# Attention scores as two 64-row tiles over four head blocks, queries placed by quarter on GpSimd, and filler matmuls at stage borders

**Profiler page.** One profiled execution on the slowest core, in us unless ns is written; L12 is line 12 of the kernel. 1 busy time (PEld: TensorE's weight loads), 2 busy tenths in 40 slices (PEclk: granted clock), 3 DMA queues, 4 the chain that ended last, 5 costly groups with the idle time before them and its releaser, 6 DMA issues. The chain is left out here.

```text
span 646.2 us, 11064 instructions; the slowest of 8 cores (637.0 to 646.2 us)
## 1 busy us (share of the span) xinstructions
PE 577.4 (89%) x4446; PEld 407.3 (63%) x4446; DVE 397.1 (61%) x710; ACT 332.0 (51%) x563; POOL 195.4 (30%) x165
## 2 busy tenths in 40 slices
PE   5899999947899999989899998798899997888997
PEld 2677777726666666767656564365478873554774
DVE  1655555678677677777157865799876721434454
ACT  3267677843677666775355616200033614455755
POOL 1345678650001000000015524122352103351653
PEclk9799999979999999999899999899996998799999
DMA  8900000002112211120000005000000000200000
GB/s 220 312 15 2 0 2 0 1 10 50 25 35 41 50 27 38 37 35 1 1 1 2 1 2 196 1 1 0 1 3 2 3 2 4 83 1 1 0 2 16
DMA packets 23090, 19.72 MB, mean 31 GB/s; under 512 B 18368, under 2 KB 20160, under 8 KB 22144
## 3 DMA queue, kind: packets, MB, share of 16 engines
q1 hardware_dynamic: 23040, 19.03, 11.4%
HBM read 15.09 MB, written 0.26 MB: 24 GB/s over the span
## 5 line engine op out<-in xcount | busy, mean ns | idle before, releaser
L847 PE MATMUL s_s_ps<-s_Kbd,s_Qbd 128*128 128x512 f32 x216 | 64.2, 436 | 19.8 <-DVE s_E L1047 10.3
L978 ACT ACTIVATE s_E<-s_E 128x1024 f32<-128x1024 f32 x36 | 38.1, 1059 | 74.0 <-DVE s_E L1047 74.0
L1045 DVE TENSOR_REDUCE s_top<-s_s_ps 128x16 f32<-128x1024 f32 x36 | 44.1, 1224 | 39.5 <-PE s_s_ps L847 25.3
L1287 POOL TENSOR_TENSOR s_h<-s_u,s_a 128x512 f32<-128x512 f32 x16 | 20.2, 1282 | 144.0 <-ACT s_u L1256 144.0
L847 PEld LDWEIGHTS s_s_ps<-s_Kbd,s_Qbd 128*128 128x128 f32 x216 | 40.9, 203 | 32.7 <-issue 21.0
L874 PEld LDWEIGHTS s_o_ps<-s_Vbd,s_PT 128*64 128x64 f32 x1152 | 36.5, 138 | 17.6 <-ACT s_PT L1008 12.8
L1047 DVE TENSOR_TENSOR s_E<-s_s_ps,s_top 128x1024 f32<-128x1024 f32 x36 | 44.1, 1224 | 1.2
L874 PE MATMUL s_o_ps<-s_Vbd,s_PT 128*64 128x18 f32 x1152 | 40.1, 212 | 3.8 <-ACT s_PT L1008 3.8
L1008 ACT COPY s_PT<-s_t_ps 128x512 f32<-128x512 f32 x72 | 38.3, 584 | 8.8 <-PE s_t_ps L861 8.6
L2358 ACT ACTIVATE s_share<-s_E 128x128 f32<-128x128 f32 (+7 forms) x8 | 5.5, 691 | 66.2 <-DVE s_E L2486 66.2
L861 PE MATMUL s_t_ps<-ident,s_E 128*128 128x128 f32 x288 | 39.2, 279 | 0.0
(11 more groups left out here) (483 smaller groups left out, 1464.3 us busy)
## 6 DMA issues: line engine op xcount, KB each, us to landing
s_Kbd<-s_K SPq DMA_DIRECT2D x112, 32.0 KB
s_C<-in_ctxT SPq DMA_DIRECT2D x9, 256.0 KB, 2.8
others<-in_xT SPq DMA_DIRECT2D x1, 1792.0 KB, 13.9
s_raw_experts<-in_s_gate SPq DMA_DIRECT2D x1, 1280.0 KB, 8.7
s_raw_experts<-in_s_up SPq DMA_DIRECT2D x1, 1280.0 KB, 11.3
s_raw_experts<-in_s_down SPq DMA_DIRECT2D x1, 1280.0 KB, 5.4
s_w_down<-in_s_down SPq DMA_DIRECT2D x1, 1024.0 KB, 12.2
s_raw_experts<-in_s_gate SPq DMA_DIRECT2D x1, 1024.0 KB, 12.9
```

The costliest lines, as they stand in the source:

```text
L847: mm = pe.matmul(s_ps[:, b], Qbd[u][:, q, at], Kbd[:, u, k, at], start=(q == 0), stop=(q == k == 1 and not masked))
L978: act.activation(E[:, pr % 2], E[:, pr % 2], ACT.Exp, scale=DH ** -0.5).then_inc(exp_ready, 1)
L1045: dve.tensor_reduce(top[:, e], s, AX_X, ALU.max).then_inc(top_ready, 1)
```

**Starting point.**

- median of 3 runs: 647.52 us (646.0 to 649.96)
- the profiled execution's own time, its span on the slowest core: 648.0 us, 646.2 us
- spans of the eight cores: 637.0 to 646.2 us
- mean granted TensorE clock by core: 0.960 to 0.976 of full speed
- busy: TensorE, VectorE, ScalarE, GpSimd: 89%, 61%, 51%, 30%
- score matmuls (216), busy: 64.2 us
- attention stage s2, attention stage s5: from 136 to about 328 us, from 541 to about 583 us

**Reference program.**

```python
def reference(x, ctx_1024, mask, ...):
    x = _layernorm(x + _L0_attn_ref(x, ...), axis=-1)          # convolution, gate, MLP
    x = _layernorm(x + _L0_xattn_ref(ctx_1024, ctx_1024, x, ...), axis=-1)
    x = _layernorm(x + _L0_ffn_ref(x, ...), axis=-1)           # experts choose tokens
    x = _layernorm(x + _L1_attn_ref(x, ...), axis=-1)          # path attention
    x = _layernorm(x + _L1_xattn_ref(x, ctx_1024, ctx_1024, mask, ...), axis=-1)
    x = _layernorm(x + _L1_ffn_ref(x, ...), axis=-1)           # top-2 experts
    return x

def _L0_xattn_ref(v, k, q, wq, bq, wk, bk, wv, bv, wo, bo):    # 16 heads of 8
    qh = _split_heads(q @ wq + bq, B)
    kh = _split_heads(k @ wk + bk, B)
    vh = _split_heads(v @ wv + bv, B)
    logits = jnp.einsum('bhqd,bhkd->bhqk', qh, kh) / jnp.sqrt(jnp.float32(DEPTH))
    weights = jax.nn.softmax(logits, axis=-1)
    attn = jnp.einsum('bhqk,bhkd->bhqd', weights, vh)
    concat = attn.transpose(0, 2, 1, 3).reshape(B, S, D_MODEL)
    return concat @ wo + bo
```

**Change tried.** Scores: keys are spread over four head blocks instead of eight, and each product is cut into two matmuls, one over partitions 0 to 63 into the first bank and one over partitions 64 to 127 into the second, with 256 columns each; a pair has twelve of them. The mask is added ahead of them instead of behind. Queries are copied whole (one ScalarE and one VectorE instruction where there were two) and then placed by quarters of 32 partitions with a multiply by a 0/1 column, on GpSimd (in s5 the low part of the first on VectorE). The zeroing of `Qbd` goes, that of `Kbd` is half as large, and so is each product of `spread`. Fillers come at the start of both attention stages, at the end of the first stage, and in path attention, where the first two steps of the loop over directions and the block steps n = 2 and 3 get more.

```diff
+HB = H // 4
...
-                    keys.fill_q(pool)
+            pool.wait_ge(keys.own_ready, 2)
+            for part in (1, 0):
+                keys.place_q(pool, keys.Qbd, sq_parts[1], part, 0)
...
                 mlp(n)
+                if not later:
+                    keep_warm(pe, g, fc_ps[:], 10)
...
-            act.wait_ge(keys.q_zeroed, 1)
-            keys.copy_q(act, keys.Qbd, mean_ps, 0)
+            act.wait_ge(var_ready, CHUNKS)
+            keys.copy_q(act, sq_parts[1], mean_ps, 0)
...
-        self.w_qkvo, self.bias, self.own = sb("w_qkvo", [P, 4, D]), sb("bias", [P, 4]), sb("own", [P, H // 2])
+        self.w_qkvo, self.bias, self.own, self.quarter = sb("w_qkvo", [P, 4, D]), sb("bias", [P, 4]), sb("own", [P, HB]), sb("quarter", [P, 2])
...
-            self.Kbd = sb("Kbd", [P, self.bufs, 2, BC, H // 2, S], F32R)
+            self.Kbd = sb("Kbd", [P, self.bufs, 2, BC, HB, S], F32R)
...
-    def copy_q(self, act, Qbd, bank, n):
+    def copy_q(self, act, whole, bank, n):
         act.wait_ge(self.q_ready, n + 1)
-        for a in range(2):
-            rows = self.rows(a)
-            act.activation(Qbd[rows, 1, :, a], bank[rows, :].rearrange("p (b s) -> p b s", s=S), ACT.Identity,
-                           bias=self.bias[rows, 0:1]).then_inc(self.q_high, 1)
...
-    def low_q(self, dve, Qbd, bank, n):
+    def low_q(self, dve, whole, bank, n):
+        dve.wait_ge(self.q_high, n + 1)
+        dve.scalar_tensor_tensor(whole[:, 0], bank[:], self.bias[:, 0:1], whole[:, 1].bitcast(F32), ALU.add, ALU.subtract).then_inc(self.q_low, 1)
+
+    def place_q(self, engine, Qbd, whole, part, n):
+
+        engine.wait_ge((self.q_low, self.q_high)[part], n + 1)
         for a in range(2):
-            rows = self.rows(a)
-            dve.wait_ge(self.q_high, 2 * n + a + 1)
-            dve.scalar_tensor_tensor(Qbd[rows, 0, :, a], bank[rows, :].rearrange("p (b s) -> p b s", s=S), self.bias[rows, 0:1],
-                                     Qbd[rows, 1, :, a].bitcast(F32), ALU.add, ALU.subtract).then_inc(self.q_copied, 1)
+            engine.tensor_scalar(Qbd[:, part, :, a], whole[:, part].bitcast(F32).rearrange("p (b s) -> p b s", s=S),
+                                 self.quarter[:, a:a + 1], None, ALU.mult).then_inc(self.q_copied, 1)
 
     def low_k(self, dve, bank, n, u):
...
-        dve.tensor_reduce(self.own[:], ident[:].rearrange("p (k h d) -> p h k d", k=2, d=DH), AX_XY, ALU.add).then_inc(self.own_ready, 1)
+        dve.tensor_reduce(self.own[:], ident[:].rearrange("p (k h d) -> p h k d", h=HB, d=DH), AX_XY, ALU.add).then_inc(self.own_ready, 1)
+        dve.tensor_reduce(self.quarter[:], ident[:].rearrange("p (r a x) -> p a r x", r=2, a=2), AX_XY, ALU.add).then_inc(self.own_ready, 1)
...
-            dve.wait_ge(self.own_ready, 1)
+            dve.wait_ge(self.own_ready, 2)
...
-            dve.tensor_tensor(Kbd[:, 0, part, at], self.K[:, 0, part, at, None, :].bitcast(F32).to_broadcast([P, 2, H // 2, S]),
-                              self.own[:, None, :, None].to_broadcast([P, 2, H // 2, S]), ALU.mult).then_inc(self.first_spread, 1)
+            dve.tensor_tensor(Kbd[:, 0, part, at], self.K[:, 0, part, at, None, :].bitcast(F32).to_broadcast([P, 2, HB, S]),
+                              self.own[:, None, :, None].to_broadcast([P, 2, HB, S]), ALU.mult).then_inc(self.first_spread, 1)
...
+        q_whole = sb("q_whole", [P, 2, W], F32R)
...
-                    sp.dma_start(Kbd[rows, u, :, :, h % (H // 2), :].bitcast(F32), K[rows, u].bitcast(F32)).then_inc(k_spread[u], 16)
+                    sp.dma_start(Kbd[rows, u, :, :, h % HB, :].bitcast(F32), K[rows, u].bitcast(F32)).then_inc(k_spread[u], 16)
...
-            for u in range(early_q, BUFS):
-                pool.memset(Qbd[u][:].bitcast(F32), 0.0).then_inc(q_zeroed, 1)
+            if not early_q:
+                keys.place_q(pool, Qbd[0], q_whole, 1, 0)
             if chunk_count > 1:
                 pool.memset(Kbd[:, 1].bitcast(F32), 0.0).then_inc(spread_zeroed, 1)
             if router:
                 router.fill(pool)
-                pool.wait_ge(norm.x_ready, norm.count(0))
-                router.split_x(pool, g)
+            for n in range(1, chunk_count):
+                for part in (1, 0):
+                    keys.place_q(pool, Qbd[n % 2], q_whole, part, n)
+                if router and n == 3:
+                    pool.wait_ge(norm.x_ready, norm.count(0))
+                    router.split_x(pool, g)
             if coming:
...
             def scores(u, pr, n):
                 if pr == 0:
-                    pe.wait_ge(q_copied, 2 * n + 2)
+                    pe.wait_ge(q_copied, 4 * n + 4)
                     if inside(n, -1):
                         pe.wait_ge(k_spread[u], (loads(n, u) - (0 if u else 16)) * H)
                 if not inside(n, -1):
                     pe.wait_ge(first_spread, 2 * pr + 2)
                 if inside(n, -1) or pr:
                     pe.wait_ge(e_ready, n * PAIRS + pr)
+                if masked:
+                    for r in range(2):
+                        rows = slice(r * S, (r + 1) * S)
+                        pe.matmul(s_ps[:, r], keys.pick[rows], keys.drop[rows], start=True, stop=False)
                 for b in range(2):
                     at = 2 * pr + b
                     for q, k in ((0, 1), (1, 0), (1, 1)):
-                        mm = pe.matmul(s_ps[:, b], Qbd[u][:, q, at], Kbd[:, u, k, at], start=(q == 0), stop=(q == k == 1 and not masked))
-                if masked:
-                    for b in range(2):
-                        mm = pe.matmul(s_ps[:, b], keys.pick[:], keys.drop[:], start=False, stop=True)
+                        for r in range(2):
+                            rows = slice(r * S, (r + 1) * S)
+                            mm = pe.matmul(s_ps[:, r, b * HB * S:(b + 1) * HB * S], Qbd[u][rows, q, at], Kbd[rows, u, k, at],
+                                           start=(q == 0 and not masked), stop=(q == k == 1 and (b == 1 or not masked)))
                 mm.then_inc(s_ready, 1)
 
             def transposes(pr, n):
...
-                        half, c = divmod(hp, H // 4)
-                        mm = pe.matmul(o_ps[b * S:(b + 1) * S, hp * 2 * DV:(hp + 1) * 2 * DV], PT[:, b * H // 4 + c, half * S:(half + 1) * S],
+                        r, a, c = hp // 4, hp // 2 % 2, hp % 2
+                        mm = pe.matmul(o_ps[b * S:(b + 1) * S, hp * 2 * DV:(hp + 1) * 2 * DV], PT[:, r * 4 + b * 2 + c, a * S:(a + 1) * S],
...
             pe.wait_ge(keys.out_copied, 2)
+            keep_warm(pe, g, o_ps[:], 12 if early_q else 14)
             scores(0, 0, 0)
+            keep_warm(pe, g, o_ps[:], 2)
             scores(0, 1, 0)
             chunks(body)
...
-                keys.low_q(dve, Qbd[0], z1, 0)
+                keys.low_q(dve, q_whole, z1, 0)
+                keys.place_q(dve, Qbd[0], q_whole, 0, 0)
...
                 if t < BLK - 2:
                     add_zeros(4)
+                else:
+                    keep_warm(pe, g, banks[:, 0], 2)
...
-                if n < 3:
-                    keep_warm(pe, g, logits_ps[:, 1], 3)
+                if n < 4:
+                    keep_warm(pe, g, logits_ps[:, 1], 5 if n > 1 else 3)
                 pe.wait_ge(qbd_ready, n)
                 per_tile(logits_ps, Qbd, n, J).then_inc(logits_ready, 1)
                 if 1 < n < NB - 1:
-                    if n == 2:
-                        keep_warm(pe, g, state_ps[:, 1], 3)
+                    if n < 4:
+                        keep_warm(pe, g, state_ps[:, 1], 5)
                     pe.wait_ge(abd_ready, n)
                     per_tile(state_ps, Abd, n, J).then_inc(state_ready, 1)
                 if n == 1:
```

More of the change, by code:

```diff
@@ L578, in _ @@
             keys.heads(dve, ident)
-            keys.low_q(dve, keys.Qbd, mean_ps, 0)
+            keys.low_q(dve, sq_parts[1], mean_ps, 0)
             dve.wait_ge(y_ready, CHUNKS)
@@ L603, in __init__ @@
         if spread:
-            self.Kbd = sb("Kbd", [P, self.bufs, 2, BC, H // 2, S], F32R)
+            self.Kbd = sb("Kbd", [P, self.bufs, 2, BC, HB, S], F32R)
         self.Qbd = None if spread else sb("Qbd", [P, 2, BC, 2, S], F32R)
-        self.q_zeroed, self.q_ready, self.q_high, self.q_copied = sem("q_zeroed"), sem("q_ready"), sem("q_high"), sem("q_copied")
+        self.q_ready, self.q_high, self.q_low, self.q_copied = sem("q_ready"), sem("q_high"), sem("q_low"), sem("q_copied")
         if masked:
-            self.mask_i, self.drop, self.pick = sb("mask_i", [S, S], I32), sb("drop", [S, 8, S], BF16), sb("pick", [S, 2 * S], BF16)
+            self.mask_i, self.drop, self.pick = sb("mask_i", [P, S], I32), sb("drop", [P, 8, S], BF16), sb("pick", [P, 2, S], BF16)
         self.weights, self.zeroed, self.ones_filled = sem("weights"), sem("zeroed"), sem("ones_filled")
@@ L615, in __init__ @@
         self.mask_ready, self.first_spread = sem("mask_ready"), sem("first_spread")
-        self.loads = 2 + masked
```

(38 more changed lines are left out.)

**After the run.** The edit hardly moved the run time (-0.41%).

The changed kernel takes 644.2 us (median of 22 runs) against 646.6 us beside it: a ratio of 0.9959, 95% interval 0.9941 to 0.9978, about 2.6 us faster. That lies outside the forecast range of 610 to 635 us, and within 1% of the time before, which the prediction had given a chance of 0.07. Ratios compare undisturbed executions alone, while a time told for an experiment is the median of all its executions; in the two experiments without the spreading of keys many were disturbed, so their ratios count, and their traces are read only where a core shows full clock.

What follows compares the result with a forecast made beforehand. The prediction took TensorE, busy 18.5 of 20 us in s2 with the score matmuls on the chain, as the bound. Its terms, 19 - 2 + 4 + 4 + 2 = 27 us, gave 620 us, between 610 and 635.

Steps and rivals of the forecast that it cites:

- Six score matmuls of 512 columns become twelve of 256 that take about 1.05 us: Scores of a pair in s2: two 64-row tiles mostly work side by side, so 1.66 us becomes about 1.05 us.
- So 0.6 us less a pair; what the scores lose, a pair loses; 19 us over 32 pairs: Attention stage s2: score matmuls lie on the chain, so each pair shortens by 0.6 us, 19 us over 32 pairs.
- The placing has a pair and a half, so 2 us in all: s2: GpSimd places queries in most of a pair and a half before the next chunk's scores; 2 us off for lateness.
- 4 us at the start of s2: Start of s2, clock 0.51, VectorE busy spreading keys: half-size products and shorter scores give 4 us.
- 4 us in s5 and 2 us in the block steps: s5: tiles and fillers shorten cold first scores, 4 us; path attention's block steps: more fillers lift the clock sooner, 2 us.
- The strongest way to a slower kernel: s2: tiles don't overlap, six further loads lie bare, 1.2 us a pair, about 675 us; slower by over 1%: chance 0.05.

**Why the prediction was wrong.**

The prediction was 620 us, 27 us faster; measured were 644.2 us against 646.6 us, ratio 0.9959. The direction was right, the size was not.

**Main cause.** The faster scores were given back by the placing of the queries on GpSimd: four instructions of 1.57 us in a row per chunk (512 tokens, four pairs) of the attention stage s2. TensorE stands 1.7 to 2.6 us for them at the first scores of a chunk, and at 31 of 56 such places on the eight cores its granted clock falls from 1.00 to 0.50. With seven filler matmuls put into each such wait, and the placing as late as ever, the clock stays at 1.00 on most cores, the stage takes 177.2 us instead of 184.5 us, and the kernel 639.5 us. Four more placings at the end of stage 1 go on for 4 us when every other engine is done; by the timeline they are the 3.8 us by which the next stage starts later, though no run moved them alone. And what there was to give back was smaller than forecast: the tiles free 0.4 us a pair, not 0.6 us, so 13 us in s2 and not 19 us.

In the mean of the cores of the profiled execution 2.8 us were gained, so 24 us of the forecast 27 us are missing. An estimate from the measured parts puts them at about 25 us: 6 us for the size of the saving, 7.3 us for the clock in s2, 5 us for waits at the first scores beyond the 2 us allowed, and 8 us at the border and start of s2, where 4 us were lost instead of gained; the later stages gave 1.4 us more than forecast.

**"Six score matmuls of 512 columns become twelve of 256 that take about 1.05 us": right.** 1.66 us became 0.97 us, as the two 64-row tiles work side by side. The Trainium skill says so ("TensorE: Matmul & The Clock Gate", Part 3: Packing small matmuls): matmuls in different row groups run concurrently. The trace agrees: 0.97 us for twelve is 0.081 us each, while half of the 0.28 us (1.66 us for six) that twice the columns took before would be 0.14 us.

**"So 0.6 us less a pair; what the scores lose, a pair loses; 19 us over 32 pairs": wrong, and this is the step that failed first.** The group of scores is 0.69 us shorter, but it starts 0.18 us later behind the transposes and overlaps less with what follows, so that TensorE is free only 0.4 us sooner in a pair: 2.32 us from the start of the transposes to the start of what follows the scores became 1.93 us. That is 1.6 us in a chunk of four pairs, 13 us over 32. Of that, 0.55 us a chunk arrived (20.92 to 20.37 us at full clock). Without the placing a chunk took 19.8 us, and without the DMAs that spread the keys as well 19.35 us, which is 1.57 us less than before and so all that the tiles free. So the placing took some 0.6 us a chunk and the spreading 0.4 us. The spreading had held nothing in the kernel before: without it that kernel kept its 20.92 us a chunk.

**"The placing has a pair and a half, so 2 us in all": wrong.** The kernel before doesn't have this instruction on GpSimd, so no row gave its price; it was costed as if four would fit. They take 6.5 us, and the next scores came 7.3 us after ScalarE's copy began, just when the placing was done; TensorE was ready for them 1.7 us earlier. At 0.6 us a chunk the wait alone makes about 4 us over seven chunks, an estimate. On VectorE the same instruction takes 0.48 us, but moving it there gave nothing (645.3 us): the spreading DMAs became the wait, and the clock fell as well. The Trainium skill ("GPSIMD Engine Reference", 4.1 Engine selection) calls GpSimd roughly line-rate for elementwise work with one input. This trace differs, 1.57 against 0.48 us for the same 128x512, and the measurement decides.

**The clock in s2: missing from the prediction.** It was counted as a gain at the cold borders and never as something that the change could lose in a stage where it stood at 1.00. It is 7.3 us in the mean of the cores, more than the waits behind which it falls cost by themselves. It also falls on different cores at different times: over 20 runs the slowest core lies 5.1 us above the mean of the eight, and 2.4 us over 14 runs of the kernel before, so about half of what the average core gained (5.1 us, 642.3 to 637.2 us, over the same runs) never reached the measured time.

**"4 us at the start of s2": wrong.** The stage starts 3.8 us later, behind the placings at the end of stage 1, and the start itself went from 5.4 to 5.6 us: the keys were spread sooner, but twelve fillers took 4.90 us ahead of the first scores, at a granted clock of 0.55. With the fillers put into the kernel before, TensorE came to them at 1.00, the same twelve took 2.75 us and the start 4.5 us.

**"4 us in s5 and 2 us in the block steps": right.** Measured 5.1 us in s5, the second attention stage, and 2.3 us in the experts and path attention together. Fillers alone gave 2.1 and 2.2 us; the rest of s5 goes with tiles and placing.

**The strongest way to a slower kernel**, tiles that don't overlap, did not happen; the one that took most of the gain, a late placing and the clock lost behind it, was named only as 2 us.

**What to carry to other kernels.**

When a change speeds up a busy engine by handing work to an idle one, lay the helper's whole chain, by the duration of that very instruction on that engine, against the time to its consumer; an idle engine is not a fast one. A wait of about 2 us on TensorE once per loop can cost more through the clock behind it than by itself (7.3 us against some 4 us here), and fillers in the wait give that back without touching the cause. Measure a saving from start to start, over the group ahead and the group behind: 0.69 us less in a group of matmuls was 0.4 us less in the pair. Before counting it times the number of iterations, list which other chains end within that saving of the one being cut: here two stood behind the score matmuls, the placing and the spreading DMAs.

**What the runs showed of the hardware.**

- The same multiply of 128x512 by a column, SBUF to SBUF, takes 1.57 us on GpSimd and 0.48 us on VectorE in the loop.
- Twelve loads of 64x128 weights spread over 0.77 us, under 0.97 us of matmuls in two row tiles.
- Behind transposes of 128 rows, scores in 64-row tiles started 1.02 us after the transposes' start; scores of 128 rows, 0.84 us after it. The transposes lasted 1.09 us both times.
- In a stage whose clock stood at 1.00, it fell to 0.62 and then 0.50 (means over 6 us each) behind a single wait of TensorE of 2.62 us; with that wait filled it stayed at 1.00 on this core. Waits of 1.69 us were followed by a fall in the early chunks of the stage and by none in most of the late ones.
- Twelve filler matmuls took 4.90 us (0.41 us each) in a stretch with a granted clock of 0.55 and 2.75 us (0.23 us each) at 1.00, so a fixed number costs most where it is meant to help.
